# Where TensorE's waits stand around the short attention products of a fused transformer block

**Profiler page.** How to read it: one execution, slowest core, us unless ns; L and a number is a source line. 1 busy time by engine, 2 the same in 40 slices (tenths; PEclk the granted TensorE clock), 3 DMA queues, 4 the chain that set the end, 5 groups by cost and what they waited for, 6 DMA issues and landing times.

```text
span 1537.5 us, 24699 instructions; the slowest of 8 cores (1532.5 to 1537.5 us)
## 1 busy us (share of the span) xinstructions
PE 1495.1 (97%) x8896; PEld 684.4 (45%) x8896; DVE 700.0 (46%) x1121; ACT 344.5 (22%) x549; POOL 214.1 (14%) x310
## 2 busy tenths in 40 slices
PE   5997999999999999999999999999999999999997
PEld 2443444444444444444444444444444444444443
DVE  1234755345543455525454345443555435455432
ACT  2442330133301332023310233002330023200110
POOL 4301123112011010220002200022000210011001
PEclk9998999999999999999999999999999999999999
DMA  9999897288442786244552456424572345514411
GB/s 144 197 191 187 136 241 161 62 174 212 123 123 75 179 231 161 62 130 148 152 150 71 131 159 158 116 69 162 157 182 77 87 157 157 161 56 123 151 42 55
DMA packets 100006, 211.90 MB, mean 138 GB/s; under 512 B 49072, under 2 KB 53168, under 8 KB 98864
## 3 DMA queue, kind: packets, MB, share of 16 engines
q1 hardware_dynamic: 75424, 127.99, 27.5%
q0 software_dynamic: 24464, 82.32, 26.7%
HBM read 214.48 MB, written 33.55 MB: 161 GB/s over the span
## 4 chain that ended last, share of the span: by engine, by line
PE 93%; DMA 5%; issue 0%; DVE 0%; SPq 0%; ACT 0%; POOL 0%; POOLq 0%; DVEq 0%; ACTq 0%
PE ps_f L662 43%; PE ps_f L678 22%; PE ps_a L545 14%; PE ps_a L523 6%; PE ps_a L616 6%; DMA wqk_s<-hT 3%; DMA xT_s<-xT 1%; DMA ring<-wqk_s 1%; PE ps_s L572 1%; PE ps_s L600 1%; DMA ring<-wgu 0%; PE ps_t L585 0%; SPq L345 0%; PE ps_s L631 0%; DVE hT L951 0%
## 5 line engine op out<-in xcount | busy, mean ns | idle before, releaser
L662 PE MATMUL ps_f<-x1T,ring 128*128 128x512 bf16 x3072 | 691.5, 380 | 8.0 <-DVE hT L951 7.6
L662 PEld LDWEIGHTS ps_f<-x1T,ring 128*128 128x128 bf16 x3072 | 294.9, 98 | 357.1 <-issue 13.3
L678 PE MATMUL ps_f<-wd_s,hT 128*128 128x512 bf16 x1536 | 335.4, 379 | 1.0 <-DVE hT L951 1.0
L939 DVE SCALAR_TENSOR_TENSOR th<-th,ps_f 128x512 f32<-128x512 f32 x192 | 131.9, 687 | 387.3 <-ACT th L833 387.3
L678 PEld LDWEIGHTS ps_f<-wd_s,hT 128*128 128x128 bf16 x1536 | 150.0, 98 | 181.1 <-issue 1.5
L833 ACT ACTIVATE th<-ps_f 128x512 f32<-128x512 f32 x192 | 114.6, 597 | 402.6 <-PE ps_f L662 402.6
L545 PE MATMUL ps_a<-xT_s,ring 128*128 128x512 bf16 x768 | 173.6, 379 | 1.6 <-DMA ring<-wqk_s 1.6
L951 DVE TENSOR_TENSOR hT<-th,ps_f 128x512 bf16<-128x512 f32 x192 | 132.0, 687 | 78.1 <-PE ps_f L662 67.0
L998 DVE SCALAR_TENSOR_TENSOR x<-ps_f,x 128x512 f32<-128x512 f32 x64 | 44.2, 691 | 182.2 <-PE ps_f L678 182.2
L545 PEld LDWEIGHTS ps_a<-xT_s,ring 128*128 128x128 bf16 x768 | 75.1, 98 | 92.5 <-issue 2.1
L616 PE MATMUL ps_a<-wo_s,aoT 128*128 128x512 bf16 x512 | 115.4, 379 | 0.0
(11 more groups left out here) (57 smaller groups left out, 721.1 us busy)
## 6 DMA issues: line engine op xcount, KB each, us to landing
ring<-wgu_s SPq DMA_DIRECT2D x144, 512.0 KB, 3.9
ring<-wgu POOLq DMA_DIRECT2D x48, 512.0 KB, 7.9
ring<-wqk_s SPq DMA_DIRECT2D x48, 512.0 KB, 4.1
x<-x POOLq DMA_DIRECT2D x32, 512.0 KB, 7.2
y<-x POOLq DMA_DIRECT2D x32, 512.0 KB, 3.0
wgu_s<-ring SPq DMA_DIRECT2D x24, 512.0 KB, 7.7
xT_s<-xT POOLq DMA_DIRECT2D x7, 1024.0 KB, 13.0
wd_s<-wd POOLq DMA_DIRECT2D x12, 512.0 KB, 64.9
```

Of the source, the lines that this page charges most:

```text
L662: i = tn.matmul(ps_f[:, b:b + 512], w[:, wi * 1024 + k * 128:wi * 1024 + (k + 1) * 128], x1T[:, k * 512:(k + 1) * 512], start=(k == 0), st ...
L678: i = tn.matmul(ps_f[:, b:b + 512], hT[:, m * 512 + l * 128:m * 512 + (l + 1) * 128], wd[:, m * E + half * 512:m * E + (half + 1) * 512], ...
L939: v.scalar_tensor_tensor(t, t, 1.0, ps_f[:, b:b + 512], ALU.add, ALU.mult).then_inc(v_st, 1)
```

**Timings so far.**

| | before |
|---|---|
| time, median of 3 runs | 1540.2 us (1539.22 to 1540.78) |
| the profiled execution's own time | 1538.99 us |
| its span, slowest core | 1537.5 us (cores 1532.5 to 1537.5) |
| PE busy | 1495.1 us (97%) |
| PEld busy | 684.4 us (45%) |
| DVE busy | 700.0 us (46%) |
| ACT busy | 344.5 us (22%) |
| mean granted TensorE clock, each core | 0.995 to 0.996 |

**Reference program.**

```python
qkv = x @ W_qkv.T + b_qkv            # x (8, 4096, 1024)
q, k, v = jnp.split(qkv, 3, axis=-1)
q = q * scaling
...
attn = jax.nn.softmax(jnp.einsum('bhnld,bhnmd->bhnlm', qb, kb), axis=-1)   # 64 x 64 blocks
out = jnp.einsum('bhnlm,bhnmd->bhnld', attn, vb)
...
x = _layernorm(x + (out @ W_out.T + b_out))
h = jax.nn.silu(x @ wg.T) * (x @ wu.T)      # wg, wu (3072, 1024), int weights / 127
x = _layernorm(x + h @ wd.T)
```

**Patch.** The waits of scores, attend and the gate product become functions of their own. In the slots, a visit (attend, scores, or both) first issues all of its waits, and those of the gate product of slot j + 1 too; then come the small products and the gate product with no wait between them. The up product keeps its own bank wait. In the prologue the waits stay where they were.

```diff
-            def scores(a, c):
-                n = NU * a + c
-                w = qk_of(a, c)
-                wait_scores_banks(("s", n))
+            def wait_scores(a, c):
+                wait_scores_banks(("s", NU * a + c))
                 tn.wait_ge(a_q, QK_NO[a, c])
                 tn.wait_ge(a_k, QK_NO[a, c])
+
+            def scores(a, c):
+                w = qk_of(a, c)
...
-            def attend(a, c):
+            def wait_attend(a, c):
                 n = NU * a + c
                 wait_scores_banks(("o", n))
                 wait_pT(tn, n)
+
+            def attend(a, c):
+                n = NU * a + c
...
-            def gate_up(s, j):
+            def wait_gate(s, j):
+                wait_tile(tn, ("gu", s, j))
+                wait_bank(ITEMS * s + 2 * j)
+
+            def gate_up(s, j, ready=False):
...
-                wait_tile(tn, tile)
+                if not ready:
+                    wait_gate(s, j)
                 w = ring_of(tile)
                 for wi, done in ((0, p_g), (1, p_u)):
                     item = ITEMS * s + 2 * j + wi
-                    wait_bank(item)
+                    if wi:
+                        wait_bank(item)
...
+            def gate_waits_ahead(a, j):
+
+                visit = unit_at(o_slot, j - 1) is not None or unit_at(s_slot, j - 1) is not None
+                return a < NS and visit and 4 <= j < MCH
+
             def attention(a, j):
-                c = unit_at(o_slot, j)
-                if c is not None:
-                    attend(a, c)
+
+                co = unit_at(o_slot, j)
+                cs = unit_at(s_slot, j)
+                if co is not None:
+                    wait_attend(a, co)
+                if cs is not None:
+                    wait_scores(a, cs)
+                if gate_waits_ahead(a, j + 1):
+                    wait_gate(a - 1, j + 1)
+                if co is not None:
+                    attend(a, co)
+                if cs is not None:
+                    scores(a, cs)
                 c = unit_at(qk_slot, j)
                 if c is not None and a > 1:
                     queries_keys(a, c)
-                c = unit_at(s_slot, j)
-                if c is not None:
-                    scores(a, c)
...
-                    gate_up(s, j)
+                    gate_up(s, j, gate_waits_ahead(a, j))
                     if more:
                         attention(a, j)
```

More of the change, by code:

```diff
@@ L705, in _ @@
                     transposes(0, c - 2)
+                wait_scores(0, c)
                 scores(0, c)
@@ L711, in _ @@
                 if c == 4:
+                    wait_attend(0, 0)
                     attend(0, 0)
@@ L715, in _ @@
                 transposes(0, c - 2)
+                wait_attend(0, c - 3)
                 attend(0, c - 3)
+                wait_scores(0, c)
                 scores(0, c)
@@ L719, in _ @@
             transposes(0, 6)
+            wait_attend(0, 5)
             attend(0, 5)
             values(1, 0, (0,))
+            wait_attend(0, 6)
             attend(0, 6)
@@ L724, in _ @@
             values(1, 0, (1,))
+            wait_attend(0, 7)
             attend(0, 7)
```

**Predicted.** TensorE was taken to bound the kernel, with only the wait instructions' own time behind short products to win: 3.4 us in double visits plus 0.6 in single ones, 4.0 us in all, giving 1536.2 us, range 1530.5 to 1541.5.

**Effect.** The kernel needs nearly the same time, 0.33% less.

The changed kernel took 0.9967 of the time of the kernel before, with a 95% interval of 0.9953 to 0.9981: 5.1 us less (2.9 to 7.2). Its runs took 1532.91, 1534.08 and 1536.15 us, beside 1539.22 to 1540.78 before. Here and in the experiments, runs in which a die had a lower granted clock are left out of the times and the comparisons (three of this kernel's six, 1622.65 to 1831.18 us).

What follows compares the result with a forecast made beforehand.

Steps and rivals of the forecast that it cites:

- What bounds the kernel, and that only the waits' own time could be won: TensorE bounds the kernel where the change acts; only the time wait instructions take in front of too-short products can be won.
- Every event has come long before: None of the moved waits holds TensorE for its event; gate and up products waited 8.0 us in all, 7.6 unaffected.
- Time and direction: Whole kernel: 1536.2 us; chances 0.54 for faster by over 0.2%, 0.36 for within 0.2%, 0.10 for slower.
- The price of a double visit: In 42 visits with both attend and scores, 0.08 us of the 0.25 us gaps would be won, 3.4 us in all.
- The price of a single visit: In 28 visits with one group of small products, 0.02 us of the 0.11 us gap would be won, 0.6 in all.
- The strongest way to the other side, six waits outlasting their cover: Ahead of each of 70 visits the gap grows from 0.09 to some 0.15 us, giving 1544.5 us; slower had 0.10.

**Why the prediction was right, and which of its terms was not.**

**What bounds the kernel, and that only the waits' own time could be won: right.** TensorE is busy 97% of the span. The listed event waits of TensorE were 29.6 us a core before and 30.1 after, and the gain is all in the distances between starts within a visit. "Every event has come long before" was not quite so: in the changed kernel attend was held up for the gate product's weight tile once on five of the eight cores, for 0.5 to 1.6 us, 5.3 us in all.

**Time and direction: right.** 1536.2 us, 4.0 less, was forecast; the ratio was 0.9967 (0.9953 to 0.9981), or 5.1 us less. That the sum came so near is in part luck, as the traces count 7.4 us in the visits, of which the whole kernel kept less.

**The price of a double visit: mis-sized by half.** The prediction took 0.08 us of the 0.25 that it saw as gaps in a double visit, 3.4 us in all, and held the rest to be products draining and weights loading. The distances fell by 0.174 us, from 0.241 to 0.147 between attend and scores and from 0.310 to 0.230 between scores and the gate product, and 42 of them make 7.3 us. It did not say which waits hold the price either. The pairs have none of their own that could be added up, and this is the main cause of the outcome: **the two waits of scores, standing between the two short groups, made both gaps longer.** With those two waits alone moved ahead, and the gate product's left behind the visit, the sum of both distances fell from 0.551 to 0.380 us, 0.377 being that of the full change, and the kernel took 0.9958 (0.9942 to 0.9974) of the time before. With the gate's waits alone moved it fell to 0.491, or 2.5 us.

**The price of a single visit: smaller than forecast.** 0.02 us of 0.11 were taken, 0.6 us in all. Visits with scores alone kept 0.251 us and those with attend alone went from 0.260 to 0.251, together 0.1 us. When waits for long past events were added behind such a group, two were free, and the third and those after cost about 0.11 us each (0.251, 0.348, 0.451 and 0.893 us to the gate product with 2, 3, 4 and 8).

**Why a wait costs here and not there.** Besides the products, the trace has a record of when each wait instruction of TensorE was issued, which the timeline leaves out. Medians over the double visits with all records, in us from attend's first product:

| kernel | scores' waits | scores' first product | gate's waits | gate's first product |
|---|---|---|---|---|
| before | 0.021, 0.132 | 0.239 | 0.312, 0.423 | 0.530 |
| before, without the wait for the query tile | 0.021 | 0.147 | 0.203, 0.314 | 0.421 |
| waits of attend and scores ahead, the gate's behind | ahead | 0.148 | 0.104, 0.215 | 0.378 |
| after | ahead | 0.147 | ahead | 0.378 |

Neighbouring waits for past events mostly stand 0.106 to 0.111 us apart. In the kernel before, scores' first product came 0.107 us after scores' second wait and the gate's 0.107 us after the gate's second, within 0.001 us in all 258 visits: both gaps were set by the waits. With scores' waits gone, the gate's first wait was issued at 0.104 us, before scores' first product had even started, and the gate product came no later than with no wait at all. So the order of instructions is worked off ahead of the products, and a wait costs only where this lead is used up. Behind a group of sixteen small products, whose starts span 0.13 us, there is little lead: one added wait was free (0.149 us), two gave the 0.24 of the kernel before. The gate's two then cost up to 0.08 us too. Ahead of a visit, large products are still queued, and 28 waits in a row left the gap at 0.098 us; with 38 it was 0.40. The Trainium skill (Advanced Engine Details and Errata, Sequencer Loop) says that the sequencer pushes engine instructions into the engine's queue and starts control instructions in its microcode; the records agree with that, if a wait of its own counts as a control instruction. The same page (Network/Comms) gives 50 to 100 ns for reading a semaphore from the sequencer on this chip; the 106 to 111 ns from one wait to the next, measured here, are a little above.

**The strongest way to the other side, six waits outlasting their cover: it did not come.** The gap ahead of a visit stayed at 0.09 us, even with 16 more waits there. (Its 70 x 0.06 = 4.2 us on 1540.2 would be 1544.4 us, not 1544.5.)

**What stays open.** The traces count 7.4 us in the visits, the mean of the cores' spans fell by 5.7, and the ratio says 5.1 (2.9 to 7.2). Of the difference 0.6 us are more waits for events; the rest is within the interval and was not followed up. In the slowest core of the profiled execution a single wait of 4.2 us for a weight tile hid most of the gain. And the means don't show whether the gate's waits, moved as well, add anything: the distances give them 0.003 us a visit, 0.1 us in all. Against it stands that a late weight tile now holds up attend. In the four profiled executions with the gate's waits ahead, attend waited 3.3 to 5.3 us for such tiles, summed over the cores; in the four with them behind, the gate product waited 0.4 to 1.4 us. How much of that the place of the waits causes isn't shown.

**What to carry to other kernels.**

In this kernel a wait whose event had long come was free behind long products and cost about 0.11 us behind short ones, once one or two were there. So in a run of short matmuls gather such waits ahead of the run, while long products are queued; 28 fitted there. A wait whose event may come late is another matter, as there it holds up the whole run. First look for waits that another one implies: deleting the wait for the query tile, which the key tile's wait covers, gave the kernel before 0.9966 (0.9951 to 0.9980) of its time with nothing moved. Read such costs from the distances between starts: in the table of waits most of them don't appear, and the rest only as "issue".

**What the runs showed of the hardware.**

- The price of a wait for a past event is not linear: none for the first between two groups of sixteen 64x64 products or the first two ahead of a large product, then 0.11 us each.
- Thirty-two small products without a wait between run at 0.147 us from group to group, against 0.241 with two waits. Both gaps of a visit answer to what stands in the first.
- A wait instruction took 0.106 to 0.111 us of issue, and the product behind it came 0.107 us after the last one, where nothing else was left to run.
- The cover ahead of a visit is deep. When the first of the 38 waits was issued, 17 large products had not started yet (median), 3.7 us at 0.216 us a step; 38 waits at 0.106 us take 4.0 us, of which 0.31 showed. The Trainium skill (Advanced Engine Details and Errata, Engine Queue Depths) gives TensorE 64 entries; with a load and a matmul for each product that would be, as an estimate, 32 products or 6.9 us. The trace stands nearer to half of that.
